# The experts' gate and up products of a gated cross-attention and expert layer, as one fp32 product each in place of three products of split operands

## The chip, the cores and the metric

The kernel runs on one core of one Trainium2 chip. The metric is the device time of one execution in microseconds (us). TensorE (PE in the profile) multiplies matrices, VectorE (DVE) and ScalarE (ACT) move results out of the accumulators and do elementwise work, GpSimd (POOL) does elementwise work and scatters rows by DMA, and SyncE's queue (SP) issues most of the loads and stores.

## The reference, cut to what matters

```python
# 16 batches of 256 tokens of 128 features; 1601 context rows each
x = x + tanh(g_xattn) * xattn(ctx, ctx, layernorm(x), ...)      # one head, softmax over 1601 rows
h = layernorm(x)                                                # 4096 tokens, 128 features
logits = einsum('td,ed->te', h, router_w)                       # 8 experts
score, top_idx = sigmoid(max(logits)), argmax(logits)
xs = h * score[:, None]
g = einsum('td,edf->etf', xs, expert_gate)                      # 128 -> 256
u = einsum('td,edf->etf', xs, expert_up)                        # 128 -> 256
eo = einsum('etf,efd->etd', silu(g) * u, expert_down)           # 256 -> 128
moe = einsum('te,etd->td', onehot(top_idx), eo)                 # each token keeps its own expert's row
shared = silu(h @ shared_gate) * (h @ shared_up) @ shared_down
out = x + tanh(g_ffn) * (moe + shared)
```

## The kernel before, in words

**Attention stage.** `over_batches` runs a software pipeline over 16 batches on each engine; the step of batch b also does later parts of batches b-1, b-2 and b-3. Every fp32 product of this stage is plain: the score products (L998), the transposes of the probabilities (L1008), and the products with the context rows (L1022). At the end of a batch's step the queue SP loads the context of a later batch (`load_context`).

**Splitting the weights.** In steps 4 to 12 of this stage the weights of the shared expert (step 4) and of the eight experts (steps 5 to 12) are loaded, 512 columns at a time (256 of gate, 256 of up), into one of two `w_raw` tiles (L299, L310). ScalarE's `split_high` (L532 to L536) copies each into the float32r tile `w_gu_hi`, and GpSimd's `split_low` (L409 to L415) writes the rest, `w_raw - w_gu_hi`, into the float32r tile `w_gu_lo`. SP waits for `w_gu_in` and `w_lo_ready` ahead of each expert's load. Each engine does the split as the last thing of its step.

**Shared expert.** After the attention stage, `shared_product` (L1114 to L1119) makes each 128 x 512 product of the shared expert out of three float32r products: high by high, high by low, low by high. The order of `gate`, `up` and `down` around the last routing steps is written out by hand.

**Item stage.** Tokens were scattered in DRAM by expert into tiles of 128 rows; a table gives the tile and the expert of each of NJ = 39 items. `over_items` runs a software pipeline of depth 2 over them: items 0 to 7 written out, items 8 to 31 in a loop of eight items a turn, the rest written out. In item m TensorE does, in this order: three float32r products for gate and up, 512 columns each (L1196 to L1198), two transposes of the hidden rows of item m-1 (L1211), the transpose of the sorted rows of item m+2 (L1171), and the two down products of item m-2 (L1224). For an item, ScalarE does Silu (L613), the copy of the turned hidden rows (L616) and `stage_high` (L604), which copies the turned tokens into `x_hi`. VectorE multiplies Silu by up (L936), and `stage_sorted` subtracts to get `x_lo` (L926) and keeps the row numbers (L927); then it keeps the down result (L942). GpSimd scatters each result by DMA (L476); SP loads the sorted rows four items ahead (L330), each as soon as the numbers of an earlier item are kept.

**Close.** TensorE goes on with the second half of the shared expert's groups while the scattered rows come back, and VectorE and GpSimd add them up for the stores.

Of the kernel before, what the change touches and what calls it, by code (L numbers as in the profile page):

```python
# [14 lines left out]
def flamingo_layer(nc, x, ctx_t, ctx_n, ctx_tail, weights, bias_row, expert_gu, expert_down, shared_gu, shared_down, out):  # L15
# [37 lines left out]
    with ctx:  # L53
# [3 lines left out]
        def pb(name, shape, dt=F32):  # L57
# [83 lines left out]

        w_gu_hi = sb("w_gu_hi", [128, 2 * FF * (E + 1)], F32R)
        w_gu_lo = sb("w_gu_lo", [128, 2 * FF * (E + 1)], F32R)
        w_raw = [sb(f"w_raw{i}", [128, 2 * FF]) for i in range(2)]
        w_down_shared = sb("w_down_shared", [128, FC * D])
# [4 lines left out]

        x_hi = [sb(f"x_hi{i}", [128, 128], F32R) for i in range(2)]
        x_lo = [sb(f"x_lo{i}", [128, 128], F32R) for i in range(2)]
        silu = [ctx_raw[0][:, i * FF:(i + 1) * FF] for i in range(2)]
# [30 lines left out]
                 "e_top_ready score_part score_ready xs_ready counted table_step table_ready "  # L184
                 "xn2_lo_ready w_down_in w_gu_in w_hi_ready w_lo_ready x_hi_ready x_lo_ready xs_turned gu_done silu_ready hid_ready hid_turned hid_t_ready down_done y_kept out_ready pool_out_ready stored "
                 "gate_done up_done wide_silu wide_hid wide_down wide_added").split()
# [39 lines left out]
        def starting(b):  # L226

            return type(b) is int and b == 0

        def splits(b):  # L230

            return type(b) is not int or b == 4

# [31 lines left out]
        def _(sp):  # L265
# [32 lines left out]
            load_context(4, 0)  # L298
            sp.dma_start(w_raw[0][:, :], shared_gu).then_inc(S["w_gu_in"], 16)  # L299
# [66 lines left out]
        def _(pool):  # L366
# [17 lines left out]

            pool.sem_inc(S["w_lo_ready"], 1)

            def number_rows():
# [20 lines left out]

            def split_low(n, par, e):  # L409

                cols = bass.ds(e * 2 * FF, 2 * FF)
                wait(pool, "w_hi_ready", n + 1)
                settle(pool)
                pool.tensor_tensor(w_gu_lo[:, cols], w_raw[par][:, :], w_gu_hi[:, cols].bitcast(F32),
                                   ALU.subtract).then_inc(S["w_lo_ready"], 1)  # L415

# [70 lines left out]
        def _(act):  # L487
# [43 lines left out]

            def split_high(n, par, e):  # L532
                cols = bass.ds(e * 2 * FF, 2 * FF)
                wait(act, "w_gu_in", 16 * n + 16)
                settle(act)
                act.activation(w_gu_hi[:, cols], w_raw[par][:, :], ACT.Copy).then_inc(S["w_hi_ready"], 1)  # L536

            def step(b, half, par, has):
# [58 lines left out]

            def stage_high(m, j):

                if type(m) is not int or m > 1:  # L600
                    wait(act, "gu_done", m - 1)
                wait(act, "xs_turned", m + 1)
                settle(act)
                act.activation(x_hi[j][:, :], ps_x[j][:, 0:128], ACT.Copy).then_inc(S["x_hi_ready"], 1)  # L604

            for m in range(2):
                stage_high(m, m)

            def item(m, group, k, has):
# [8 lines left out]
                if has(2):  # L618
                    stage_high(m + 2, j)

# [7 lines left out]
        def _(dve):  # L628
# [292 lines left out]

            def stage_sorted(m, j, k):

                wait(dve, "x_hi_ready", m + 1)
                settle(dve)
                dve.tensor_tensor(x_lo[j][:, :], ps_x[j][:, 0:128], x_hi[j][:, :].bitcast(F32), ALU.subtract).then_inc(S["x_lo_ready"], 1)  # L926
                dve.tensor_copy(numbers[:, bass.ds(m, 1)], x_sorted[k][:, D:D + 1]).then_inc(S["numbers_kept"], 1)  # L927

            for m in range(2):
                stage_sorted(m, m, m)  # L930

            def item(m, group, k, has):
# [4 lines left out]
                if has(2):  # L937
                    stage_sorted(m + 2, j, (k + 2) % DEPTH)
                if has(-2):
# [26 lines left out]
        def _(pe):  # L966
# [144 lines left out]
            pe.wait_ge(S["ld_ffn"], 16)  # L1111
            pe.wait_ge(S["w_lo_ready"], 2 + E)

            def shared_product(out_bank, g, column):  # L1114

                cols = slice(E * 2 * FF + column, E * 2 * FF + column + 128)
# [51 lines left out]
            def turn_sorted(m, k, group):  # L1168
                wait(pe, x_sorted_in[k], 16 * group + 16)
                wait(pe, "x_lo_ready", m - 1)  # L1170
                pe.transpose(ps_x[k % 2][:, 0:128], x_sorted[k][:, 0:D], ident[:, :]).then_inc(S["xs_turned"], 1)  # L1171
# [14 lines left out]
            def item(m, group, k, has):  # L1186
# [3 lines left out]
                if has(0):  # L1190
                    e = snapped[k] = weights(k)
                    wait(pe, "x_lo_ready", m + 1)
# [86 lines left out]
```

## Time and profile before

| | before |
|---|---|
| device time, three runs | median 380.53 us (380.06 to 381.42) |
| profiled execution | 380.98 us, of which the span is 379.3 us |
| TensorE matmul busy | 360.9 us, 95% |
| VectorE busy | 243.9 us, 64% |
| ScalarE busy | 181.3 us, 48% |
| GpSimd busy | 162.9 us, 43% |

The span is the stretch from the first instruction to the last; the device time holds the 1.7 us around it too. Busy time of matmuls counts their whole pipelined duration, so that neighbours overlap: the duration of one is longer than the place it takes in a stream. What a product takes of TensorE's stream is read from the start of one to the start of the next. A plain fp32 product stands in the trace as two matmul records (x2), a float32r one as a single record.

### The profile page before, as it was taken

Reading aid. Unit: us, or ns where it says so; the run is one execution under the profiler, and the core shown is the slowest. Engines: PE = TensorE matmul, PEld = TensorE weight load, DVE = VectorE, ACT = ScalarE, POOL = GpSimd, SP = SyncE. Lnnn points to the kernel's source line nnn. Section 1 sums busy time; section 2 is a strip of 40 time slices with the busy share of each in tenths; the row PEclk is TensorE's granted clock in tenths of the full one; section 3 lists DMA queues with packets and bytes.
Section 4 is the critical chain, followed back from the end, with each engine's and each line's share of the span. In section 5 each row is a group of like instructions: output and inputs, shape, how many; then the busy total and the mean of one; then the engine's idle time right before and its main releaser. Section 6 shows DMA issues by size and latency. Waiting matters only on the chain.

```text
span 379.3 us, 7956 instructions
## 1 busy us (share of the span) xinstructions
PE 360.9 (95%) x2040; PEld 286.6 (76%) x2041; DVE 243.9 (64%) x818; ACT 181.3 (48%) x436; POOL 162.9 (43%) x250
## 2 busy tenths in 40 slices
PE   7889999999999999999999999998994999999994
PEld 6567777777777877778787787877883887888783
DVE  2654757668676677766777667765584566666444
ACT  2345455554555545555456554462550454555320
POOL 6101203344535555355453544324571365666640
PEclk9999999999999999999999999999999899999999
DMA  6950431615336054261541614300412233232174
GB/s 221 379 139 8 168 102 73 223 24 199 122 95 215 13 202 125 90 214 24 190 135 80 188 41 149 100 2 15 127 56 55 60 84 84 84 83 76 50 279 166
DMA packets 22314, 44.95 MB, mean 119 GB/s; under 512 B 3024, under 2 KB 14944, under 8 KB 22032
## 3 DMA queue, kind: packets, MB, share of 16 engines
q1 hardware_dynamic: 19888, 39.70, 32.5%
q0 software_dynamic: 2400, 4.94, 3.9%
q8 instruction: 12, 0.20, 0.2%
q14 instruction: 14, 0.11, 0.1%
HBM read 36.87 MB, written 7.76 MB: 118 GB/s over the span
## 4 chain that ended last, share of the span: by engine, by line
PE 87%; DMA 3%; DVE 3%; issue 2%; ACT 2%; POOL 1%; SPq 1%; POOLq 0%; DVEq 0%; ACTq 0%
PE ps_o L1022 23%; PE ps_s L998 23%; PE ps_t L1008 12%; PE ps_t L1224 4%; PE ps_s L1196 3%; PE ps_s L1197 3%; PE ps_s L1198 2%; PE ps_t L1135 2%; PE ps_s L1211 2%; DMA row_in<-bias_row 2%; PE ps_o L1030 2%; PE ps_q L986 2%; PE ps_s L1117 2%; PE ps_s L1119 1%; PE ps_s L1118 1%
## 5 line engine op out<-in xcount | busy, mean ns | idle before, releaser
L998 PE MATMUL ps_s<-ctx_raw,q_t 128*128 128x512 f32 (+2 forms) x256 | 108.1, 506 | 2.9 <-ACT probs L505 2.6
L1022 PE MATMUL ps_o<-probs_t_all,ctx_rows_all 128*128 128x256 f32 (+1 forms) x416 | 99.2, 379 | 0.0
L1022 PEld LDWEIGHTS ps_o<-probs_t_all,ctx_rows_all 128*128 128x128 f32 (+1 forms) x416 | 76.5, 190 | 12.0
L662 DVE TENSOR_REDUCE mx<-ps_s 128x1 f32<-128x768 f32 x64 | 63.0, 986 | 22.6 <-PE ps_s L998 22.0
L512 ACT ACTIVATE probs_t_all<-ps_t 128x512 f32<-128x512 f32 x64 | 38.2, 597 | 78.5 <-PE ps_t L1008 78.5
L1008 PEld LDWEIGHTS ps_t<-ident,probs 128*128 128x128 f32 (+1 forms) x416 | 51.9, 141 | 30.6 <-issue 24.1
L505 ACT ACTIVATE probs<-ps_s,neg_max 128x768 f32<-128x768 f32 x64 | 59.0, 925 | 30.8 <-DVE neg_max L665 30.8
L1008 PE MATMUL ps_t<-ident,probs 128*128 128x128 f32 (+1 forms) x416 | 66.2, 273 | 0.2 <-ACT probs_t_all L512 0.2
L446 POOL DMA_INDIRECT sorted_x<-xs,row_new x32 | 33.1, 1035 | 52.6 <-DVE row_new L752 40.3
L476 POOL DMA_INDIRECT token_y<-probs,numbers x39 | 37.4, 959 | 34.3 <-DVE probs L942 19.6
L998 PEld LDWEIGHTS ps_s<-ctx_raw,q_t 128*128 128x128 f32 x256 | 40.0, 191 | 5.2 <-issue 2.9
L613 ACT ACTIVATE ctx_raw<-ps_s 128x256 f32<-128x256 f32 x39 | 14.9, 383 | 28.9 <-PE ps_s L1198 28.2
L398 POOL TENSOR_SCALAR mv<-mv 128x2 f32<-128x2 f32 x16 | 3.5, 218 | 55.6 <-DVE mv L641 55.5
L936 DVE TENSOR_TENSOR ctx_raw<-ps_s,ctx_raw 128x256 f32<-128x256 f32 x39 | 16.6, 424 | 15.7 <-ACT ctx_raw L613 15.7
L686 DVE SCALAR_TENSOR_TENSOR X<-ps_o,den_inv,X 128x128 f32<-128x128 f32 (+1 forms) x32 | 9.8, 346 | 26.2 <-PE ps_o L1030 26.2
L1224 PE MATMUL ps_t<-ctx_rows_all,ctx_raw 128*128 x156 | 24.2, 277 | 0.0
L672 DVE COPY probs_t_all<-ps_t 128x512 f32<-128x512 f32 x32 | 21.8, 680 | 0.0
L1224 PEld LDWEIGHTS ps_t<-ctx_rows_all,ctx_raw 128*128 128x128 f32 x156 | 20.5, 191 | 0.6 <-issue 0.2
L648 DVE TENSOR_SCALAR xn<-X,mv,rstd 128x128 f32<-128x128 f32 (+1 forms) x32 | 9.6, 344 | 17.2 <-POOL rstd L400 17.2
L1196 PE MATMUL ps_s<-w_gu_hi,x_hi 128*128 x39 | 19.4, 498 | 0.7 <-DVE ctx_raw L936 0.7
L420 POOL TENSOR_TENSOR X<-X,b_vo 128x256 f32<-128x256 f32 (+1 forms) x16 | 11.6, 725 | 14.2 <-DVE xn L648 12.3
L1135 PE MATMUL ps_t<-w_down_shared,ctx_raw 128*128 128x128 f32 x96 | 14.4, 279 | 3.0 <-DVE probs_t_all L880 2.8
(152 smaller groups left out, 594.3 us busy)
## 6 DMA issues: line engine op xcount, KB each, us to landing
ctx_raw<-ctx_t SPq DMA_DIRECT2D x16, 800.5 KB, 6.2
ctx_rows_all<-ctx_n SPq DMA_DIRECT2D x16, 768.0 KB
probs<-sorted_x SPq DMA_DIRECT2D x39, 64.5 KB, 1.8
w_raw<-expert_gu SPq DMA_DIRECT2D x8, 256.0 KB, 4.8
probs_t_all<-token_y SPq DMA_DIRECT2D x2, 1024.0 KB, 6.3
out<-X SPq DMA_DIRECT2D x8, 256.0 KB, 2.3
X<-x SPq DMA_DIRECT2D x1, 1792.0 KB, 15.1
token_y<-probs,numbers POOLq DMA_INDIRECT x39, 2.2
```

The source lines that it names most:

```text
L446: pool.indirect_dma_start(sorted_x[:, :], bass.IndirectOffsetOnAxis(row_new[par][:, t:t + 1], 0), xs[par][:, t, :], None).then_inc(scatter ...
L476: pool.indirect_dma_start(token_y[:, :], bass.IndirectOffsetOnAxis(numbers[:, j:j + 1], 0), y_sorted[j % DEPTH][:, :], None).then_inc(y_ou ...
L505: act.activation(probs[t][:, lo:hi], ps_s[:, 2 * BANK * k:2 * BANK * k + hi - lo], ACT.Exp, bias=neg_max[:, t:t + 1], accum_out=den[:, par ...
L512: act.activation(probs_t[par][:, 4 * g:4 * g + 4, t, :], ps_t[0][:, :].rearrange("p (c q) -> p c q", c=4), ACT.Copy).then_inc(S["pt_act"], 1)
L662: dve.tensor_reduce(mx[:, t, k:k + 1], ps_s[:, 2 * BANK * k:2 * BANK * k + hi - lo], AX.X, ALU.max, negate=True).then_inc(S["max_part"], 1)
L672: dve.tensor_copy(probs_t[par][:, 4:8, t, :], ps_t[1][:, :].rearrange("p (c q) -> p c q", c=4)).then_inc(S["pt_dve"], 1)
L998: pe.matmul(ps_s[:, k * BANK:k * BANK + cols.stop - cols.start], q_t[par][:, t * 128:(t + 1) * 128], ctx_raw[par][:, cols], start=True, st ...
L1008: last = pe.transpose(ps_t[g % 2][0:n, (c % 4) * 128:(c % 4 + 1) * 128], probs[t][:, c * 128:c * 128 + n], ident[:, :])
L1022: last = pe.matmul(ps_o[:, 0:T * 128], ctx_rows[par][0:n, c, :], probs_t[par][0:n, c, :, :].rearrange("p t q -> p (t q)"), start=(c == 0), ...
L1135: last = pe.matmul(ps_y[g % 2][:, n * D:(n + 1) * D], hid_wide[g % 2][c][:, n * 128:(n + 1) * 128], w_down_shared[:, c * D:(c + 1) * D], s ...
L1196: pe.matmul(ps_gu[j], x_hi[j][:, :], w_gu_hi[:, cols], start=True, stop=False)
L1224: last = pe.matmul(ps_y[j][:, 0:D], hid_t[j][:, c, :], w_down[:, bass.ds((e * FC + c) * D, D)], start=(c == 0), stop=(c == FC - 1))
```

## The change

The experts' weights are loaded unsplit, each into its own columns of a standing fp32 tile `w_gu` of all eight experts, and are no longer split. Only the shared expert keeps its split, from a single `w_raw`, with one-expert tiles `w_gu_hi` and `w_gu_lo`. SP issues the experts' loads without the two waits. In the item stage the turned tokens are copied once into an fp32 tile `x_t` (`keep_sorted`, on ScalarE), VectorE only keeps the numbers (`keep_numbers`), and gate and up are one plain fp32 product of `x_t` and `w_gu`. TensorE waits for all the experts' loads ahead of the item stage. The shared expert's products are not changed.

```diff
-        w_gu_hi = sb("w_gu_hi", [128, 2 * FF * (E + 1)], F32R)
-        w_gu_lo = sb("w_gu_lo", [128, 2 * FF * (E + 1)], F32R)
-        w_raw = [sb(f"w_raw{i}", [128, 2 * FF]) for i in range(2)]
+        w_gu = sb("w_gu", [128, 2 * FF * E])
+        w_gu_hi = sb("w_gu_hi", [128, 2 * FF], F32R)
+        w_gu_lo = sb("w_gu_lo", [128, 2 * FF], F32R)
+        w_raw = sb("w_raw", [128, 2 * FF])
...
-        x_hi = [sb(f"x_hi{i}", [128, 128], F32R) for i in range(2)]
-        x_lo = [sb(f"x_lo{i}", [128, 128], F32R) for i in range(2)]
+        x_t = [sb(f"x_t{i}", [128, 128]) for i in range(2)]
...
                     load_context(e + 5, 1 - k)
-                    wait(sp, "w_gu_in", 16 * e + 16)
-                    settle(sp)
-                    wait(sp, "w_lo_ready", e + 1)
-                    settle(sp)
-                    sp.dma_start(w_raw[1 - k][:, :], expert_gu[:, e, :]).then_inc(S["w_gu_in"], 16)
+                    sp.dma_start(w_gu[:, bass.ds(e * 2 * FF, 2 * FF)], expert_gu[:, e, :]).then_inc(S["w_gu_in"], 16)
...
-                if splits(b):
-                    split_low(b - 4, par, b - 5 if type(b) is not int else E)
+                if type(b) is int and b == 4:
+                    split_low()
...
-                if splits(b):
-                    split_high(b - 4, par, b - 5 if type(b) is not int else E)
+                if type(b) is int and b == 4:
+                    split_high()
...
-            def stage_high(m, j):
+            def keep_sorted(m, j):
...
-                act.activation(x_hi[j][:, :], ps_x[j][:, 0:128], ACT.Copy).then_inc(S["x_hi_ready"], 1)
+                act.activation(x_t[j][:, :], ps_x[j][:, 0:128], ACT.Copy).then_inc(S["x_t_ready"], 1)
...
-                wait(dve, "x_hi_ready", m + 1)
+                wait(dve, "xs_turned", m + 1)
                 settle(dve)
-                dve.tensor_tensor(x_lo[j][:, :], ps_x[j][:, 0:128], x_hi[j][:, :].bitcast(F32), ALU.subtract).then_inc(S["x_lo_ready"], 1)
                 dve.tensor_copy(numbers[:, bass.ds(m, 1)], x_sorted[k][:, D:D + 1]).then_inc(S["numbers_kept"], 1)
...
-            pe.wait_ge(S["w_lo_ready"], 2 + E)
+            pe.wait_ge(S["w_lo_ready"], 1)
...
-                    pe.matmul(ps_gu[j], x_hi[j][:, :], w_gu_hi[:, cols], start=True, stop=False)
-                    pe.matmul(ps_gu[j], x_hi[j][:, :], w_gu_lo[:, cols], start=False, stop=False)
-                    pe.matmul(ps_gu[j], x_lo[j][:, :], w_gu_hi[:, cols], start=False, stop=True).then_inc(S["gu_done"], 1)
+                    pe.matmul(ps_gu[j], x_t[j][:, :], w_gu[:, cols], start=True, stop=True).then_inc(S["gu_done"], 1)
...
             pe.wait_ge(S["w_down_in"], 16)
+            pe.wait_ge(S["w_gu_in"], 16 * E)
```

## Rows read from the trace of the kernel before

**Rows 1.** Busy time of each engine by stretch (second number), clock, DMA

```profile
core 0: us, PE busy (x) PEld busy (x) DVE busy (x) ACT busy (x) POOL busy (x), PEclk, DMA share, GB/s
20.00:252.00 232.00, 230.58 (x1235) 178.51 (x1233) 158.15 (x528) 122.48 (x271) 94.95 (x153) 1.00 0.36 118
292.00:353.00 61.00, 60.03 (x374) 50.51 (x375) 39.30 (x152) 31.59 (x113) 32.99 (x35) 0.97 0.29 78
```

**Rows 2.** Timeline of TensorE, once a batch: start, duration, engine, line

```profile
34.34 0.59 PE L986 MATMUL ps_q<-xn_t,m_qk 128*128 128x256 f32 x2
...
222.66 0.59 PE L986 MATMUL ps_q<-xn_t,m_qk 128*128 128x256 f32 x2
238.35 0.59 PE L986 MATMUL ps_q<-xn_t,m_qk 128*128 128x256 f32 x2
```

**Rows 3.** Instructions on the tile w_raw: ns min/median/max, first and last start

```profile
L536 ACT ACTIVATE w_gu_hi<-w_raw x9: 621/621/631, 84.0 to 209.6; 128x512 f32 x8, 128x512 fp32r<-128x512 f32 x1
L414 POOL TENSOR_TENSOR w_gu_lo<-w_raw,w_gu_hi x9: 1271/1284/1287, 85.4 to 211.1; 128x512 f32 x8, 128x512 fp32r<-128x512 f32 x1
L310 SPq DMA_DIRECT2D w_raw<-expert_gu x8: 333/340/343, 85.3 to 195.1; - x8
```

**Rows 4.** Timeline of TensorE, one item of the item stage

```profile
302.08 0.61 PE L1224 MATMUL ps_t<-ctx_rows_all,ctx_raw 128*128 x4
302.44 0.47 PE L1196 MATMUL ps_s<-w_gu_hi,x_hi 128*128 x1
302.76 0.39 PE L1197 MATMUL ps_s<-w_gu_lo,x_hi 128*128 x1
302.99 0.39 PE L1198 MATMUL ps_s<-w_gu_hi,x_lo 128*128 x1
303.22 0.38 PE L1211 MATMUL ps_s<-ident,ctx_raw 128*128 128x128 f32 x2
303.44 0.27 PE L1171 MATMUL ps_q<-ident,probs 128*128 128x128 f32 x1
303.55 0.61 PE L1224 MATMUL ps_t<-ctx_rows_all,ctx_raw 128*128 x4
303.91 0.48 PE L1196 MATMUL ps_s<-w_gu_hi,x_hi 128*128 x1
```

**Rows 5.** Timeline of TensorE in the attention stage, plain fp32 products

```profile
164.63 1.02 PE L998 MATMUL ps_s<-ctx_raw,q_t 128*128 128x512 f32 x2
165.49 0.60 PE L1008 MATMUL ps_t<-ident,probs 128*128 128x128 f32 x4
165.92 0.44 PE L998 MATMUL ps_s<-ctx_raw,q_t 128*128 128x321 f32 x1
```

**Rows 6.** Instructions of line 1196: ns min/median/max, first and last start

```profile
L1196 PE MATMUL ps_s<-w_gu_hi,x_hi x39: 475/478/789, 292.6 to 352.2; 128*128 x39
```

**Rows 7.** Timeline around four late items, idle before in brackets

```profile
315.62 0.14 PEld L1171 LDWEIGHTS ps_q<-ident,probs 128*128 128x128 f32 x1 [0.21 <-DMA probs<-sorted_x]
316.49 0.49 PE L1196 MATMUL ps_s<-w_gu_hi,x_hi 128*128 x1
318.56 0.19 PEld L1196 LDWEIGHTS ps_s<-w_gu_hi,x_hi 128*128 128x128 f32 x1 [0.52 <-issue]
331.11 0.19 PEld L1196 LDWEIGHTS ps_s<-w_gu_hi,x_hi 128*128 128x128 f32 x1 [0.51 <-issue]
```

**Rows 8.** Timeline of TensorE, early items

```profile
294.35 0.63 PE L1197 MATMUL ps_s<-w_gu_lo,x_hi 128*128 x1
294.77 0.63 PE L1198 MATMUL ps_s<-w_gu_hi,x_lo 128*128 x1
296.69 0.42 PE L1198 MATMUL ps_s<-w_gu_hi,x_lo 128*128 x1
```

**Rows 9.** Costliest groups from 291 to 353: busy us, mean ns, idle before

```profile
L476 POOL DMA_INDIRECT token_y<-probs,numbers x35 | 33.6, 959 | 33.1 <-DVE probs L942 19.6 <-issue 13.5
L936 DVE TENSOR_TENSOR ctx_raw<-ps_s,ctx_raw 128x256 f32<-128x256 f32 x38 | 16.1, 424 | 15.0 <-ACT ctx_raw L613 15.0
L613 ACT ACTIVATE ctx_raw<-ps_s 128x256 f32<-128x256 f32 x38 | 14.6, 383 | 28.2 <-PE ps_s L1198 27.5 <-issue 0.7
L926 DVE TENSOR_TENSOR x_lo<-ps_q,x_hi 128x128 fp32r<-128x128 f32 x20 | 5.8, 292 | 4.6 <-ACT x_hi L604 2.3
```

More of the change, by code:

```diff
@@ L184, in flamingo_layer @@
                  "e_top_ready score_part score_ready xs_ready counted table_step table_ready "
-                 "xn2_lo_ready w_down_in w_gu_in w_hi_ready w_lo_ready x_hi_ready x_lo_ready xs_turned gu_done silu_ready hid_ready hid_turned hid_t_ready down_done y_kept out_ready pool_out_ready stored "
+                 "xn2_lo_ready w_down_in w_raw_in w_gu_in w_hi_ready w_lo_ready x_t_ready xs_turned gu_done silu_ready hid_ready hid_turned hid_t_ready down_done y_kept out_ready pool_out_ready stored "
                  "gate_done up_done wide_silu wide_hid wide_down wide_added").split()
@@ L228, in starting @@
             return type(b) is int and b == 0
-        def splits(b):
-            return type(b) is not int or b == 4
         def over_items(eng, count, step):
@@ L298, in _ @@
             load_context(4, 0)
-            sp.dma_start(w_raw[0][:, :], shared_gu).then_inc(S["w_gu_in"], 16)
+            sp.dma_start(w_raw[:, :], shared_gu).then_inc(S["w_raw_in"], 16)
             sp.dma_start(w_down_shared[:, :].rearrange("f (c d) -> f c d", c=FC),
@@ L383, in _ @@
                                pattern=[[1, 128]], channel_multiplier=-1).then_inc(S["matrix_ready"], 1)
-            pool.sem_inc(S["w_lo_ready"], 1)
             def number_rows():
@@ L407, in reciprocal_std2, with split_low @@
                 pool.tensor_tensor(rstd2[:, par, :], mv2[:, par, :, 1], powers[:, 0, :], ALU.pow).then_inc(S["rstd2_ready"], 1)
[L409 to L415, printed above, removed]
+            def split_low():
+                pool.wait_ge(S["w_hi_ready"], 1)
+                pool.tensor_tensor(w_gu_lo[:, :], w_raw[:, :], w_gu_hi[:, :].bitcast(F32), ALU.subtract).then_inc(S["w_lo_ready"], 1)
             def add_bias(b):
@@ L530, in exp_top, with split_high @@
                 act.activation(e_top[:, par, :], top[:, par, :], ACT.Exp, scale=-1.0).then_inc(S["e_top_ready"], 1)
[L532 to L536, printed above, removed]
+            def split_high():
+                act.wait_ge(S["w_raw_in"], 16)
+                act.activation(w_gu_hi[:, :], w_raw[:, :], ACT.Copy).then_inc(S["w_hi_ready"], 1)
             def step(b, half, par, has):
@@ L603, in stage_high @@
                 settle(act)
-                act.activation(x_hi[j][:, :], ps_x[j][:, 0:128], ACT.Copy).then_inc(S["x_hi_ready"], 1)
+                act.activation(x_t[j][:, :], ps_x[j][:, 0:128], ACT.Copy).then_inc(S["x_t_ready"], 1)
             for m in range(2):
-                stage_high(m, m)
+                keep_sorted(m, m)
             def item(m, group, k, has):
@@ L618, in item @@
                 if has(2):
-                    stage_high(m + 2, j)
+                    keep_sorted(m + 2, j)
             over_items(act, NJ, item)
@@ L920, in _, with keep_numbers @@
             add_shared(FIRST - 1)
-            def stage_sorted(m, j, k):
-                wait(dve, "x_hi_ready", m + 1)
+            def keep_numbers(m, k):
+                wait(dve, "xs_turned", m + 1)
                 settle(dve)
-                dve.tensor_tensor(x_lo[j][:, :], ps_x[j][:, 0:128], x_hi[j][:, :].bitcast(F32), ALU.subtract).then_inc(S["x_lo_ready"], 1)
                 dve.tensor_copy(numbers[:, bass.ds(m, 1)], x_sorted[k][:, D:D + 1]).then_inc(S["numbers_kept"], 1)
             for m in range(2):
-                stage_sorted(m, m, m)
+                keep_numbers(m, m)
             def item(m, group, k, has):
@@ L937, in item @@
                 if has(2):
-                    stage_sorted(m + 2, j, (k + 2) % DEPTH)
+                    keep_numbers(m + 2, (k + 2) % DEPTH)
                 if has(-2):
@@ L1111, in _ @@
             pe.wait_ge(S["ld_ffn"], 16)
-            pe.wait_ge(S["w_lo_ready"], 2 + E)
+            pe.wait_ge(S["w_lo_ready"], 1)
             def shared_product(out_bank, g, column):
-                cols = slice(E * 2 * FF + column, E * 2 * FF + column + 128)
+                cols = slice(column, column + 128)
                 pe.matmul(out_bank, w_gu_hi[:, cols], tokens(xn2_hi, g), start=True, stop=False)
@@ L1169, in turn_sorted @@
                 wait(pe, x_sorted_in[k], 16 * group + 16)
-                wait(pe, "x_lo_ready", m - 1)
+                wait(pe, "x_t_ready", m - 1)
                 pe.transpose(ps_x[k % 2][:, 0:128], x_sorted[k][:, 0:D], ident[:, :]).then_inc(S["xs_turned"], 1)
@@ L1191, in item @@
                     e = snapped[k] = weights(k)
-                    wait(pe, "x_lo_ready", m + 1)
+                    wait(pe, "x_t_ready", m + 1)
                     wait(pe, "hid_ready", m - 1)
```

## Prediction

> **What bounds the kernel now.** First I read the busy time by stretch. In the attention stage TensorE is busy for 230.6 of 232 us, in the item stage for 60.0 of 61 us, and no other engine reaches 70% of either [rows 1]. So in both stages a cost counts only if it lengthens TensorE's stream or stops it. A full busy share doesn't prove a full stream, since durations overlap; so I went on to the timeline and worked with the distances between starts.
>
> In the attention stage one product that occurs once a batch gives the beat: 13 beats from 34.34 to 238.35 us are 204.0 us, 15.69 us each; the last one alone, 222.66 to 238.35, is 15.69 us too [rows 2]. The splits of the weights start from 84.0 to 211.1 us [rows 3], so most of the 13 beats hold one and the last holds none. The beat is the same. The attention stage doesn't feel the splits.
>
> In the item stage one item shows how full the stream is. The four down records from 302.08 on take 0.11 us each (as the four before the next item do, starting 0.11 us after the single transpose at 303.44), so they hand over at about 302.52, although the next item's first product is recorded from 302.44. From there the three float32r products end where the transposes start, at 303.22: 0.70 us, 0.23 each, which is also the distance of L1197 from L1198. Two transposes are 0.22, one is 0.11, four down records 0.44. That is 0.70 + 0.77 = 1.47 us, and the next item does start 1.47 us after this one [rows 4]. So there is no gap: such an item is as long as its TensorE work.
>
> Over the stage the 39 items start from 292.6 to 352.2 us, 38 distances of 1.57 us [rows 6]. That is 0.10 us above 1.47, in all 59.6 - 38 x 1.47 = 3.7 us of loss. It lies at a few places. At two turns of the item loop TensorE's weight load sat idle for 0.52 and 0.51 us for "issue", and one transpose waited 0.21 us for its sorted rows and its item's successor came late [rows 7]. Early on, records last 0.63 us where 0.39 is usual, and start 0.42 us apart in place of 0.23 [rows 8, 4]: TensorE at the lower of its two clock levels (1.2 GHz in place of 2.4), after the idle stretch ahead of the items; the granted clock of the stage is 0.97 for that reason [rows 1]. From just before 294.35 to about 296.7, some 2.6 us, half the work is done: that costs 1.3 us of the 3.7.
>
> **The change part by part.** *Splits out of the attention stage.* Eight ScalarE copies of 0.62 us and eight GpSimd subtractions of 1.28 us go [rows 3]. Their cover is TensorE's full stream; beats with and without them are equal [rows 2], so I price this at 0. If the cover were gone it would be at most 8 x 0.62 = 5.0 us of gain; equal beats exclude it.
>
> *SP without the two waits, loads straight into `w_gu`.* The same eight loads of the same bytes; the first is issued at 85.3 us and the last at 195.1 [rows 3]. They stand behind `load_context`, which is paced by TensorE itself, and the split they waited for had ended about a beat earlier. What is queued behind them is the next context load, equally paced. They leave at the same times: 0. The new wait for all eight ahead of the items comes some 90 us after the last load: 0.
>
> *VectorE loses `x_lo`, ScalarE's copy stays.* 39 x 0.29 us leave VectorE, 11.4 us [rows 9]. They lie beside the products: `x_lo` of an item is made about two items ahead of its use, and VectorE is busy for 39.3 of 61 us [rows 1]. Price 0 while TensorE is full. The numbers are kept sooner, so SP loads sorted rows sooner; that helps only the rare late row, below.
>
> *Three float32r products become one plain fp32 product.* This is the term that counts. The trace has that very form, 128x128 stationary by 512 columns in fp32, in the score products: start at 164.63, the next work at 165.49, so 0.86 us for its two records. The following four transpose records take 0.43 us, 0.11 each, as in the item stage, so the neighbours are comparable [rows 5, 4]. The three products took 0.70 us. The difference is +0.16 us an item. 39 items x 0.16 = +6.4 us (0.163 unrounded, from 0.43 a record). Nothing hides it: the stream was full, and after the change it is full with 0.86 + 0.77 = 1.63 us. The bound from below for this term is nothing less than 0.14 (0.85 against 0.71, by the last digit of the rows), from above 0.18: 5.5 to 7.0 us.
>
> Does a slower engine take over at 1.63? ScalarE's and VectorE's chain for a hidden tile is 0.38 + 0.42 us [rows 9] plus hand-overs, and it must fit beside the next gate-and-up product and what stands around it in the item: it gets 0.16 us more room. GpSimd's scatter takes 0.96 us and some 0.5 of issue, 1.5 us an item [rows 9]: it fits in 1.63 more easily than it fitted in 1.47. So none does.
>
> *What is given back.* The late places have an origin outside TensorE, and TensorE's queue now holds 0.16 us more work while that goes on. I take back 0.16 at the four borders of the item loop (entry, two turns, exit), 0.15 at the first sorted tiles, where TensorE waits for DMA anyway, and some 0.15 at later late rows: 0.9 us. Bounds: nothing, if the instruction supply is late relative to the last product; and 2.4 us, all of the 3.7 that is not clock. The clock term I leave: if the slow stretch is the same length of time, it loses as much work as now.
>
> Could a whole plain product cost only 0.43 us, the time of one of its records? The row says no: both records are needed for one product of 512 columns, and the next work starts 0.86 us after the first [rows 5]. The Trainium skill has a rule that could be read the other way: Perfetto Trace Analysis, Engine Utilization, halves (not quarters) TensorE's output rate for its FP32_LOW_HIGH case; by that rule the sum would be that of rival E below, and the trace doesn't agree with that reading.
>
> **Sum.** 380.98 us (span 379.3 and 1.7 around it) + 6.4 - 0.9 = 386.5 us for such an execution. The profiled execution lies 0.45 us above the median of the runs shown, so the median should be at 386.0 us, +5.5 us or 1.4%.
>
> **The rivals.** *A, all lateness is absorbed:* the loop borders and late rows vanish in the longer items. +6.4 - 2.4 = +4.0 us, 384.5. For it: SP and VectorE get freer. Against: the borders are idle for "issue", and a longer product early in an item does little for instructions that come at its end.
>
> *B, the slow clock lasts longer or comes again:* its stretch of 2.6 us [rows 8] is doubled. Another 1.3 us: +5.5 + 1.3 = +6.8, 387.3, and 388.0 without the part given back. For it: TensorE's idle time ahead of the items stays as it is. Against: the fp32 product keeps it as busy as before.
>
> *C, weight loads bound the item loop (the faster side):* per item there are three loads for gate and up and seven others; one of three goes. A load lasts 0.19 us [rows 7]; if those loads stood in the path, taking one away and adding no column time that counts would give 39 x 0.19 = -7.4 us, 373.1. It decides from the point where a load costs the stream more than the 0.16 us that the columns add. For it: loads are busy for 50.5 of 61 us [rows 1]. Against: 4 down records with a load each pass in 0.44 us [rows 4], so a load takes less than 0.11 us of the stream, and it hides under a product of 0.23.
> For this mechanism speaks the Trainium skill too, Perfetto Trace Analysis, Identifying the Most-Contended Engine: judge TensorE by the busy share of LDWEIGHTS, not by that of matmuls. The share in the trace is 83% in this stage and would fall.
>
> *D, no difference that can be measured:* some price of the split operands unseen here, on VectorE or in the attention stage, gives the 5.5 us back. Equal beats speak against it [rows 2]; 380.5.
>
> *E, a plain product at half rate:* 512 columns in 0.43 us, so each item 0.70 - 0.43 = 0.27 us shorter, -10.5 us, 370.0. For it: a single record takes 0.43 [rows 5]. Against: it never comes alone for 512 columns.
>
> **How the numbers follow.** Chances: forecast 0.75, A 0.10, B 0.09, C 0.02, E 0.01, D 0.03. The forecast's own range is 384.6 to 387.6: 5.5 to 7.0 less 0 to 1.4 us. With A at its lower side (5.5 - 2.4 = +3.1) and B at its upper, and run scatter, I give 383.6 to 388.0; less than 2 in 10 is left out. A measurement of this kernel can tell about 0.3% (1.1 us) from no change. Forecast, A and B are all slower by more: 0.94; D is the same, 0.03; C and E faster, 0.03.
>
> **What the next profile would show.** The gate-and-up line as two records an item, followed by the transposes 0.86 us after the down records' end; undisturbed items 1.63 us apart; first to last item about 65 us in place of 59.6; the attention beat still 15.69 us and the first item still at about 292.6; VectorE less busy by 11 us, ScalarE by 5, GpSimd by 10. I would be wrong if an fp32 product next to short ones took other than 0.86 us, if the items' distance were set by something else (then TensorE's gaps would show in each item), or if the beat of the attention stage moved.

## The result and the profile after

The changed kernel takes 384.84 us (median of 4, 384.43 to 385.13); the kernel before, measured beside it, 380.98 us. The medians differ by +3.9 us; the ratio is 1.0094, 95% interval 1.0071 to 1.0118, which is +3.6 us (2.7 to 4.5): slower. The forecast was 386.0, +5.5 us, range 383.6 to 388.0. The direction and the main term came as forecast; the amount given back was larger than I had priced, and the time came out near rival A's 384.5. The time was missed by 1.2 us and the change by 1.6 or more, because the kernel before came out 0.45 us higher beside it than in the runs that the forecast started from: that the time looks nearer is luck.

The page of the changed kernel, its span and first part (engine, busy us, share, instructions):

```profile
span 382.9 us, 7709 instructions
PE 365.3 (95%) x2001; PEld 278.6 (73%) x2002; DVE 234.0 (61%) x779; ACT 176.9 (46%) x428; POOL 152.6 (40%) x242
```

VectorE is 9.9 us less busy, ScalarE 4.4 and GpSimd 10.3, and the kernel is slower all the same. Next, the busy time of the item stage in the same stretch as in [rows 1]:

```profile
292.00:353.00 61.00, 60.94 (x317) 40.14 (x318) 27.59 (x107) 29.95 (x108) 31.45 (x33) 0.97 0.28 75
```

Weight loads (second number after the stretch) fall from 50.5 to 40.1 us and VectorE from 39.3 to 27.6, while TensorE's matmul row goes from 60.0 to 60.9. (The stretch holds about 36 items now and 39 before, so part of each fall is fewer items.) The beat of the attention stage, TensorE's timeline as in [rows 2]:

```profile
34.28 0.60 PE L970 MATMUL ps_q<-xn_t,m_qk 128*128 128x256 f32 x2
...
238.30 0.59 PE L970 MATMUL ps_q<-xn_t,m_qk 128*128 128x256 f32 x2
```

13 beats in 204.0 us, as before: the splits that left this stage were worth nothing in it. One undisturbed item of the item stage, TensorE's timeline, beside [rows 4]:

```profile
305.92 0.61 PE L1206 MATMUL ps_t<-ctx_rows_all,ctx_raw 128*128 x4
306.37 1.02 PE L1180 MATMUL ps_s<-w_gu,x_t 128*128 x2
307.23 0.38 PE L1193 MATMUL ps_s<-ident,ctx_raw 128*128 128x128 f32 x2
307.45 0.27 PE L1155 MATMUL ps_q<-ident,probs 128*128 128x128 f32 x1
307.56 0.61 PE L1206 MATMUL ps_t<-ctx_rows_all,ctx_raw 128*128 x4
```

The two records of the plain product take 306.37 to 307.23, 0.86 us, where the three float32r products took 0.70. The next item starts at 308.01, 1.64 us on. All that came as forecast. And the place where the kernel before lost most, the first turn of TensorE's item loop (there the item after the turn came 2.1 us after its predecessor, at 318.56 after 316.49, [rows 7]):

```profile
317.82 1.02 PE L1180 MATMUL ps_s<-w_gu,x_t 128*128 x2
...
319.59 1.12 PE L1180 MATMUL ps_s<-w_gu,x_t 128*128 x2
...
321.33 0.59 PE L1180 MATMUL ps_s<-w_gu,x_t 128*128 x1
```

Now the distances are 1.77 and 1.74, only 0.13 and 0.10 above 1.64. Most of the loss at that turn has gone.

**Where the 3.6 us of the span went.** Here and below, the distances are those between the starts of the items' first gate-and-up product in each version's profile. The first item starts at 292.37 in place of 292.56: -0.2. From the first to the last item's start it is 63.35 in place of 59.64 us: +3.7. From the last item's start to the end of the span it is 27.2 in place of 27.1: +0.1. So all of it lies in the items. There 38 distances of +0.165 us make +6.3; hence 2.6 us came back (from 59.6 the prediction expected about 65).

To see where, I split each stage in two. The first five distances hold the low clock and the first sorted tiles. For the 33 distances from item 5 to item 38 I subtract 33 times the work of one item on TensorE; I call what is left the excess. (The last distance lacks a transpose, 0.11 us, in every version, so each excess is too low by 0.1, alike.) Before: item 5 starts at 300.95, item 38 at 352.20; 51.25 - 33 x 1.47 = 2.7 us. After: 301.47 and 355.72; 54.25 - 33 x 1.635 = 0.3 us. So 2.4 us of the 2.6 lie there, and the first five distances account for 0.1 (8.39 and 9.10 us, 1.0 and 0.9 above five whole items' work; the first two items do less than a whole item's work, in both kernels).

### The profile page after: what moved, and what is told of

Its sections match the earlier page's. It is cut to its first block, busy times and chain, and to the rows that moved or that the text cites. A ratio compares the mean times of both kernels' runs of the same rounds, so it can differ in the third digit from the quotient of the medians.

```text
span 382.9 us, 7709 instructions
## 1 busy us (share of the span) xinstructions
PE 365.3 (95%) x2001; PEld 278.6 (73%) x2002; DVE 234.0 (61%) x779; ACT 176.9 (46%) x428; POOL 152.6 (40%) x242
## 4 chain that ended last, share of the span: by engine, by line
PE 88%; DMA 3%; DVE 2%; issue 2%; ACT 2%; POOL 1%; SPq 1%; POOLq 0%; DVEq 0%; ACTq 0%
PE ps_o L1006 23%; PE ps_s L982 22%; PE ps_t L992 12%; PE ps_s L1180 9%; PE ps_t L1206 5%; PE ps_t L1119 2%; PE ps_s L1193 2%; PE ps_o L1014 2%; DMA row_in<-bias_row 2%; PE ps_q L970 2%; PE ps_s L1101 2%; PE ps_s L1103 1%; PE ps_s L1102 1%; PE ps_q L1038 1%; PE ps_q L1030 1%
## 5 line engine op out<-in xcount | busy, mean ns | idle before, releaser
L1180 PE MATMUL ps_s<-w_gu,x_t 128*128 x78 | 41.7, 617 | 0.0
L1193 PEld LDWEIGHTS ps_s<-ident,ctx_raw 128*128 128x128 f32 x78 | 11.2, 143 | 21.1 <-issue 13.7
L388 POOL TENSOR_SCALAR mv<-mv 128x2 f32<-128x2 f32 x16 | 3.5, 219 | 56.8 <-DVE mv L626 56.7
L395 POOL TENSOR_SCALAR mv<-mv 128x2 f32<-128x2 f32 x16 | 3.5, 218 | 39.0 <-DVE mv L686 39.0
```

What stands on the lines that cost most here:

```text
L1180: pe.matmul(ps_gu[j], x_t[j][:, :], w_gu[:, cols], start=True, stop=True).then_inc(S["gu_done"], 1)
L1193: last = pe.transpose(ps_ht[1 - j][:, c * 128:(c + 1) * 128], hid[1 - j][:, c * 128:(c + 1) * 128], ident[:, :])
```

## The experiments

Three theories of what gave the 2.4 us back. Theory 1: the late places of the item loop are TensorE's instructions coming late, and the change lets fewer of them into an item. Theory 2: they were VectorE's `x_lo` and the late row numbers. Theory 3: whatever comes late, a longer product leaves it more room. Each experiment was profiled and timed beside the kernel before, whose median was 380.97 us beside the first four, 381.60 beside the next four and 381.36 or 381.35 beside the rest. So versions of different sets are compared by their ratios, and an expected time is held against the ratio where that matters.

**halves** (the changed kernel)

```diff
-                    pe.matmul(ps_gu[j], x_t[j][:, :], w_gu[:, cols], start=True, stop=True).then_inc(S["gu_done"], 1)
+                    pe.matmul(ps_gu[j][:, 0:FF], x_t[j][:, :], w_gu[:, bass.ds(e * 2 * FF, FF)], start=True, stop=True)
+                    pe.matmul(ps_gu[j][:, FF:2 * FF], x_t[j][:, :], w_gu[:, bass.ds(e * 2 * FF + FF, FF)], start=True, stop=True).then_inc(S["gu_done"], 1)
```

> The changed kernel, with the plain product cut in two of 256 columns: the same columns, four matmul records of 0.22 us in place of two of 0.43, two more weight loads. Theory 1 (the late places of the item loop are TensorE's instruction supply, and the change gave them back by having fewer instructions in an item): the losses at the turns of the loop come back, undisturbed items stay at 1.64 us, first to last item 64.0 to 65.5 us in place of 63.35, time 385.5 to 387. Theory 2 (they were the wait for VectorE's x_lo and the late row numbers): 384.8, nothing moves. Theory 3 (any longer product gives room, however many instructions): 384.8, nothing moves.

385.15 us (ratio to before 1.0108, 1.0081 to 1.0135); first to last item 63.5 us; excess 0.6 in place of 0.3 us. One item in TensorE's timeline:

```profile
310.73 0.60 PE L1179 MATMUL ps_s<-w_gu,x_t 128*128 x2
311.16 0.60 PE L1180 MATMUL ps_s<-w_gu,x_t 128*128 x2
311.59 0.38 PE L1193 MATMUL ps_s<-ident,ctx_raw 128*128 128x128 f32 x2
```

Four records and four loads pass in the same 0.86 us as two did. Two more weight loads an item cost the stream nothing, which refutes the mechanism of rival C. The time lies between the two expectations and, with the intervals overlapping, can't be told from the changed kernel's; in the profile more instructions bring back only 0.3 us at this item length, about half of it at the two turns.

**rest_back** (the changed kernel)

```diff
-                wait(dve, "xs_turned", m + 1)
+                wait(dve, "x_t_ready", m + 1)
                 settle(dve)
+                dve.tensor_tensor(x_rest[k % 2][:, :], ps_x[k % 2][:, 0:128], x_t[k % 2][:, :], ALU.subtract).then_inc(S["x_rest_ready"], 1)
...
-                wait(pe, "x_t_ready", m - 1)
+                wait(pe, "x_rest_ready", m - 1)
...
-                    wait(pe, "x_t_ready", m + 1)
+                    wait(pe, "x_rest_ready", m + 1)
```

> The changed kernel, but VectorE again subtracts the copied rows from the turned ones (the result is used by nobody), keeps the numbers only after ScalarE's copy, and TensorE waits for the subtraction. Theory 2: the 2.5 us that the change gave back are lost again, time 386.5 to 387.5. Theories 1 and 3: no instruction of TensorE changes, 384.8, first to last item 63.35 us.

385.61 us (1.0131, 1.0098 to 1.0165). Its first to last item is 63.3 us and its excess 0.5 us: the subtraction and its waits are back and the items are as fast. The time is not the 384.8 that theories 1 and 3 gave: all four runs, from 385.52 on, are above the highest of the changed kernel, 385.13. The profile has that difference elsewhere. The span is 1.0 us longer and the first item starts 1.0 us later, at 293.39, and the product that gives the beat of the attention stage is already 0.95 us later than the 34.28 of the changed kernel, ahead of anything that this edit changes in the work:

```profile
35.23 0.59 PE L972 MATMUL ps_q<-xn_t,m_qk 128*128 128x256 f32 x2
```

Why the start is later is open. For the items Theory 2 falls in the changed kernel.

**no_rest** (the kernel before; the low part of the tokens is left out of the result)

```diff
-                wait(dve, "x_hi_ready", m + 1)
+                wait(dve, "xs_turned", m + 1)
                 settle(dve)
-                dve.tensor_tensor(x_lo[j][:, :], ps_x[j][:, 0:128], x_hi[j][:, :].bitcast(F32), ALU.subtract).then_inc(S["x_lo_ready"], 1)
...
-                    pe.matmul(ps_gu[j], x_lo[j][:, :], w_gu_hi[:, cols], start=False, stop=True).then_inc(S["gu_done"], 1)
+                    pe.matmul(ps_gu[j], x_hi[j][:, :], w_gu_hi[:, cols], start=False, stop=True).then_inc(S["gu_done"], 1)
```

> The kernel before without VectorE's x_lo: the third float32r product uses x_hi again (that part of the result is left out), numbers are kept right after the transpose. TensorE's instructions are the same. Theory 2: the late places go, first to last item 57 to 57.5 us in place of 59.6, time 378 to 379. Theories 1 and 3: no change beyond 0.3 us, 380.5 to 381.0.

380.54 us (0.9994, 0.9975 to 1.0014): no difference. Its excess is 2.0 us where before had 2.7, and it lacks one late item of the profile of before, but the three losses at turns and exit of the loop stand (2.08, 2.02 and 1.75 us). Theory 2 falls here too, as a cause of more than 0.7 us; for 0.7 us it is not excluded.

**before_written_out** (the kernel before; `over_items` gets an argument that leaves the loop out, used by TensorE alone)

```diff
-            looped = max(0, (count - 2) // DEPTH - first) // 2 * 2
+            looped = max(0, (count - 2) // DEPTH - first) // 2 * 2 if loop else 0
...
-            over_items(pe, NJ, item)
+            over_items(pe, NJ, item, loop=False)
```

> The kernel before with TensorE's items all written out, no loop on TensorE for them; the other engines keep their loops. Theory 1: the losses at entry, turns and exit (0.13 + 0.6 + 0.7 + 0.4 us) go, first to last item about 57.8 us, time 378.7 to 379.5. Theories 2 and 3: the loop of TensorE isn't the cause, 380.5 to 381.0. The price of straight-line code may be other late instructions; then gains and losses lie at other items.

379.22 us (0.9957, 0.9940 to 0.9975), first to last item 57.4 us, excess 0.7 us. Of the 2.7 us that the kernel before lost from item 5 on, 2.0 go with TensorE's loop; its entry, turns and exit alone are 0.13 + 0.61 + 0.70 + 0.41 = 1.85 us.

**after_written_out** is the same edit of the changed kernel.

> The changed kernel with TensorE's items all written out. In the kernel before this took 2.3 us off the items and 1.7 us off the time. If the change had already hidden these turns, 0.4 us at most is left (0.25 and 0.17 us at two turns): 384.4 to 384.9. Against the kernel before with its items written out, the change then costs nearer the whole +6.4 us: 5.2 us or more. If the turns cost the same in both, 383.1.

385.46 us, ratio to before 1.0093 (1.0060 to 1.0125), the same as the changed kernel's. Its items from the fourth on are 1.63 to 1.64 us apart without exception, excess 0 (-0.1). So in the changed kernel the loop had 0.3 to 0.4 us left to cost. Its profiled execution lost more than that at the low clock: busy time, then granted clock, by stretch:

```profile
292.00:300.00 8.00, 7.33 (x19) 3.78 (x20) 1.60 (x7) 2.81 (x10) 0.00 (x0) 0.56 0.18 47
300.00:310.00 10.00, 10.00 (x56) 6.68 (x55) 4.63 (x20) 5.06 (x19) 5.51 (x6) 1.00 0.26 73
```

The clock is 0.56 in the stretch where the changed kernel's profile had 0.79. Written out against written out, by the two ratios to the kernel before (the two were timed in different sets), the change costs 1.0093 / 0.9957 = 1.0137, or 5.2 us. With the two intervals that is about 3.8 to 6.6 us, so the times alone can't tell it from the 3.9 us with the loop. The starts of the items can: from item 5 to item 38 the change costs 53.84 - 49.19 = 4.65 us written out and 54.25 - 51.25 = 3.0 with the loop, where the product's term alone is 33 x 0.165 = 5.4.

**narrow** (the changed kernel; the last 96 columns of up are left out)

```diff
-                    cols = bass.ds(e * 2 * FF, 2 * FF)
-                    pe.matmul(ps_gu[j], x_t[j][:, :], w_gu[:, cols], start=True, stop=True).then_inc(S["gu_done"], 1)
+                    cols = bass.ds(e * 2 * FF, 416)
+                    pe.matmul(ps_gu[j][:, 0:416], x_t[j][:, :], w_gu[:, cols], start=True, stop=True).then_inc(S["gu_done"], 1)
```

> The changed kernel with the plain product made over 416 of the 512 columns (the last 96 columns of up are left out), so that its two records should take 0.70 us, as the three float32r products did, and an item 1.47 us. If room is what counts (theory 3: the lateness at the turns is hidden by a longer product), the losses of the kernel before come back: first to last item 59 to 60 us, time 380.5 to 381.5. If it is the form of the product (fewer instructions and loads on TensorE, or the lighter VectorE), they stay away: first to last item about 57.2 us, time 378 to 379.

380.12 us (0.9956, 0.9929 to 0.9982). A plain product of about the time of the three float32r ones, TensorE's timeline:

```profile
310.59 0.86 PE L1180 MATMUL ps_s<-w_gu,x_t 128*128 x2
311.30 0.38 PE L1193 MATMUL ps_s<-ident,ctx_raw 128*128 128x128 f32 x2
```

With 0.71 us for the product the excess is 1.7 us: between before (2.7) and after (0.3). Neither expectation held alone. From the first to the last item it is 57.4 us, which the form's expectation gave (57.2), but 1.2 us of what it saves there against the kernel before lie in the first five distances, 7.18 us in place of 8.39, which had the full clock in this execution. The ratio, taken of 380.97, is 379.3 us, between the two expected times. At the same room the changed form loses 1.0 us less in items 5 to 38; the other 1.4 us of the 2.4 are room. And had the plain product taken 0.71 us, the change would have made the kernel faster, by 0.4% (0.2 to 0.7).

**four_products** (the kernel before)

```diff
                     pe.matmul(ps_gu[j], x_hi[j][:, :], w_gu_lo[:, cols], start=False, stop=False)
+                    pe.matmul(ps_gu[j], x_lo[j][:, :], w_gu_lo[:, cols], start=False, stop=False)
```

> The kernel before with a fourth float32r product an item, x_lo by w_gu_lo: 0.93 us in place of 0.70, an item 1.70 us, and more instructions than any other version. Theory 3 (room): the losses shrink to those of the changed kernel or less, first to last item 65.5 to 66.3 us, time about 380.97 + 39 x 0.23 - 2.5 = 387.5. If the form with fewer instructions is needed: the losses stay at 3.7 us or grow, first to last item over 68 us, time 390 or more.

386.93 us (1.0146, 1.0080 to 1.0212). Four float32r products, TensorE's timeline:

```profile
316.49 0.48 PE L1196 MATMUL ps_s<-w_gu_hi,x_hi 128*128 x1
316.81 0.40 PE L1197 MATMUL ps_s<-w_gu_lo,x_hi 128*128 x1
317.04 0.39 PE L1198 MATMUL ps_s<-w_gu_lo,x_lo 128*128 x1
317.27 0.39 PE L1199 MATMUL ps_s<-w_gu_hi,x_lo 128*128 x1
317.50 0.38 PE L1212 MATMUL ps_s<-ident,ctx_raw 128*128 128x128 f32 x2
```

An item is 1.70 us, and the excess is 0.2 us with the old form, all of VectorE's work and the loop: its two turns lose 0.10 us each where the kernel before lost 0.61 and 0.70. From the first to the last item it is 64.4 us, below the expected 65.5 to 66.3, as this execution had the full clock in its first items (8.06 us for the first five distances). The interval of the time is wide; the starts of the items decide here. Room alone hides the lateness: theory 3.

**two_products** (the kernel before; `x_hi` by `w_gu_lo` is left out)

```diff
-                    pe.matmul(ps_gu[j], x_hi[j][:, :], w_gu_lo[:, cols], start=False, stop=False)
```

> The kernel before with two of the three float32r products an item (x_hi by w_gu_lo is left out): TensorE's work is 1.47 - 0.23 = 1.24 us an item. If room is what hides lateness, less room shows more of it: the excess over 1.24 us an item grows beyond the 2.7 us of the kernel before (items 5 to 38), and GpSimd's 1.27 us an item becomes a floor; distance about 1.3 us, time 376 to 377.5. If lateness doesn't depend on room: 1.24 us an item, 372.0.

376.55 us (0.9874, 0.9844 to 0.9903). The work of an item falls by 0.23 us, to 1.24, which would be 9.1 us for 39; only some 4.8 us arrive. The excess has grown to 6.0 us (item 5 at 300.39, item 38 at 347.33). Lateness shows everywhere now: the distances alternate between about 1.26 and 1.39 to 1.54 us. A wait for VectorE appears in TensorE's weight-load row:

```profile
321.64 0.40 PE L1197 MATMUL ps_s<-w_gu_hi,x_lo 128*128 x1
321.78 0.25 PEld L1210 LDWEIGHTS ps_s<-ident,ctx_raw 128*128 128x128 f32 x2 [0.18 <-DVE ctx_raw L936]
321.88 0.38 PE L1210 MATMUL ps_s<-ident,ctx_raw 128*128 128x128 f32 x2
```

It does not show that the chain of Silu and multiplication holds TensorE. The product before that load starts at 321.64 and the one after it at 321.88, 0.24 us on, so the stream lost nothing to it; and the changed kernel, whose items are undisturbed, has more of this wait. The first row is the changed kernel's, the second that of two_products (waits from 300 to 347 us: total, times, longest):

```profile
PEld ps_s L1193 <- DVE ctx_raw L920: 4.5, 19, 0.2
```

```profile
PEld ps_s L1210 <- DVE ctx_raw L936: 1.2, 6, 0.2
```

What holds the items of two_products at 1.42 us on average is not shown.

**narrow_halves** (narrow, cut in two of 208 columns)

```diff
-                    pe.matmul(ps_gu[j][:, 0:416], x_t[j][:, :], w_gu[:, cols], start=True, stop=True).then_inc(S["gu_done"], 1)
+                    pe.matmul(ps_gu[j][:, 0:208], x_t[j][:, :], w_gu[:, bass.ds(e * 2 * FF, 208)], start=True, stop=True)
+                    pe.matmul(ps_gu[j][:, 208:416], x_t[j][:, :], w_gu[:, bass.ds(e * 2 * FF + 208, 208)], start=True, stop=True).then_inc(S["gu_done"], 1)
```

> The narrow version (416 of the 512 columns; the last 96 of up are left out) with its plain product cut in two of 208 columns: the room of the kernel before (1.47 us an item), the lighter VectorE of the changed one, and four records and four loads for the product. The narrow version lost 1.7 us in items 5 to 38, the kernel before 2.7. If the number of TensorE's instructions makes that difference of 1.0 us, this one loses 2.5 us or more and takes 381 or more; if it doesn't, 1.5 to 2.0 us, and 380.1 as narrow.

380.80 us (0.9988, 0.9977 to 0.9999), excess 2.3 us (item 5 at 301.27, item 38 at 352.12; 50.85 - 48.5). It lies between the two expectations, nearer to the first: more instructions on TensorE bring back 0.6 us when there is little room, and 0.3 us when there is more (halves). The times point the same way (ratio 0.9988 against narrow's 0.9956), though the ends of the two intervals overlap. Theory 1 holds for that part.

**splits_back** (the changed kernel; the eight splits go to tiles that nobody reads, and SP waits as before)

```diff
+                if type(b) is not int:
+                    cols = bass.ds((b - 5) * 2 * FF, 2 * FF)
+                    wait(act, "w_gu_in", 16 * (b - 4) + 16)
+                    settle(act)
+                    act.activation(junk_hi[:, cols], w_gu[:, cols], ACT.Copy).then_inc(S["junk_ready"], 1)
...
+                    pool.tensor_tensor(junk_lo[:, cols], w_gu[:, cols], junk_hi[:, cols].bitcast(F32), ALU.subtract).then_inc(S["junk_done"], 1)
...
+                    wait(sp, "w_gu_in", 16 * e + 16)
+                    settle(sp)
+                    wait(sp, "junk_done", e + 1)
+                    settle(sp)
```

> The changed kernel with the eight experts' splits put back in the attention stage, results used by nobody, and with SP's two waits ahead of each load. As predicted (TensorE's stream covers them): the beat of the attention stage stays at 15.70 us, no difference to the changed kernel, 384.4 to 385.2. A rival in which the splits cost something there: up to 1 us longer, visible as a longer beat.

385.44 us, ratio to before 1.0099 (1.0066 to 1.0132), against 1.0094 for the changed kernel: no difference that can be told. Once a batch, TensorE's timeline:

```profile
36.65 0.59 PE L988 MATMUL ps_q<-xn_t,m_qk 128*128 128x256 f32 x2
...
240.66 0.60 PE L988 MATMUL ps_q<-xn_t,m_qk 128*128 128x256 f32 x2
```

13 beats in 204.0 us with the splits, as without.

**before_filled** and **before_best** put 30 small products on either side of the last down product ahead of the items; before_best also has TensorE's items written out.

```diff
+            idle(ps_o, 30)
             down(FIRST - 1)
+            idle(ps_o, 30)
```

> The kernel before with 30 small bf16 products (128 columns, nobody reads them) on either side of the last down product ahead of the items, so that TensorE isn't idle for 2 us twice. If the low granted clock of the first items (0.79 from 292 to 300 us) comes from that idle time, it stays at 1.00, the first five distances lose at most 0.3 us in place of 1.0, and the time is 379.7 to 380.3. If it doesn't come from it, or the small products come in the way of the sorted rows, 381 or more.

380.46 us (0.9973, 0.9959 to 0.9987).

> The kernel before with TensorE's items written out and with the small products ahead of the items: 1.7 us from the turns and 1.0 us from the clock, time 378.0 to 378.8. If the two are not independent, or written-out code and clock work against each other, 379 or more.

378.91 us (0.9929, 0.9905 to 0.9953): the fastest version that computes the whole reference, faster than both kernels. Beside the kernel before in the same set, before_filled saves 1.0 us, as expected, and before_best 2.7. Stretch 292 to 300 us of before_filled, then of before_best (busy of TensorE, its loads, VectorE, ScalarE, GpSimd, then the clock):

```profile
292.00:300.00 8.00, 6.72 (x46) 4.65 (x44) 3.45 (x15) 2.76 (x10) 0.00 (x0) 1.00 0.22 51
```

```profile
292.00:300.00 8.00, 6.21 (x39) 4.65 (x36) 2.35 (x10) 2.07 (x7) 0.00 (x0) 0.79 0.21 50
```

The same filling, once with the full clock and once with the low one. With the full clock the first five distances of before_filled take 7.29 us in place of 8.39, the 1.0 us that was expected. That its profile is still long, the longest of its twelve runs, comes from the start: its beat product starts at 36.76 us in place of 34.34, after a clock of 0.91 in the first 20 us where the kernel before had 1.00. The profile of before_best is the longest of its runs too.

The mean clock over the span, recorded for every run, tells more than the two profiles. No run of the kernel before or of any version without the filling is above 0.996. Four of the twelve runs of before_filled, at 379.6 to 380.4 us, and three of the seven of before_best, at 378.2 to 378.9, have 1.000: no low stretch at all. The runs of before_filled at 0.995 or 0.996 take 380.2 us and more, 380.8 in the median against 380.0. So the filling does keep the clock up, in some executions and not in others, and that is worth about 0.8 us to them. Narrow and four_products, without filling, had 1.00 from 292 to 300 us too, but 0.86 from 280 to 292, where TensorE waits anyway.

The excess of items 5 to 38 beside the room, worked out from the starts as above. Each is of one execution. Three pairs run the same items in this stretch and show how well the measure repeats: before and before_filled 2.7 and 2.5, before_written_out and before_best 0.7 and 0.7, after and splits_back 0.3 and 0.3.

| version | item work, us | form of the product | excess, us |
|---|---|---|---|
| two_products | 1.24 | 2 float32r | 6.0 |
| before | 1.47 | 3 float32r | 2.7 |
| before_filled | 1.47 | 3 float32r | 2.5 |
| narrow_halves | 1.47 | 4 fp32 records | 2.3 |
| no_rest | 1.47 | 3 float32r, no subtraction | 2.0 |
| narrow | 1.47 | 2 fp32 records | 1.7 |
| before_written_out, before_best | 1.47 | 3 float32r, no loop on TensorE | 0.7 |
| halves | 1.635 | 4 fp32 records | 0.6 |
| rest_back | 1.635 | 2 fp32 records, with the subtraction | 0.5 |
| after, splits_back | 1.635 | 2 fp32 records | 0.3 |
| after_written_out | 1.635 | 2 fp32 records, no loop on TensorE | -0.1 |
| four_products | 1.70 | 4 float32r | 0.2 |

## Why the prediction was right, point by point, and where it was off

**TensorE's stream bounds both stages: right.** VectorE, ScalarE and GpSimd lost 24.6 us of work together and the time rose. The Trainium skill, Perfetto Trace Analysis, Identifying the Most-Contended Engine, would have one judge TensorE by the busy share of LDWEIGHTS, together with the share of peak arithmetic: here that busy share fell (50.5 to 40.1 us of 61) in a stage that got longer, and the two loads that halves added cost nothing. For this stage the distance between starts was the reading that held. No other engine took over at 1.635 us an item. GpSimd's 1.5 us an item in the prediction was too high, since it counted idle time: in two_products scatters start 1.26 us apart.

**Attention stage at 0: right.** 13 beats take 204.0 us before, after and with the splits put back.

**Three float32r products against one plain: right.** 0.70 and 0.86 us, item 1.47 and 1.635. The score product of the attention stage, a row of another stage with the same form and size, gave the exact price. Rival E (a plain product at half rate) is out: both records follow each other for 0.86 us, so the trace does not agree with the half rate for FP32_LOW_HIGH of the Trainium skill, Perfetto Trace Analysis, Engine Utilization, if it is read as the rate of a whole fp32 product; against float32r (0.23 us) it is nearer a quarter.

**What is given back: the step that was mis-sized.** I took back 0.9 us, 0.16 at each place; it was 2.4 us in items 5 to 38 and 0.1 to 0.2 ahead of them, which is more even than my upper bound of 2.4. That bound rested on a loss of 3.7 us of which 1.3 were clock, and both were counted too low: the first two items and the last distance hold 1.2 us less work than whole items, so the loss was 4.9, and a granted clock of 0.79 over the 8 us from 292 on is 1.7 us of lost work. The excess isn't a few fixed delays from which 0.16 is taken. It falls steeply with room: 6.0, 2.7 and 0.2 us at 1.24, 1.47 and 1.70 us of work with float32r products. Also the form matters where room is short: 1.0 us from before to narrow. More instructions for TensorE are worth 0.6 of it (narrow_halves), the subtraction on VectorE up to 0.7 (no_rest); with an excess that repeats to about 0.2, their shares can't be told more exactly. That the loss is tied to TensorE's own item loop is shown by before_written_out, which removes 2.0 of the 2.7 us. With the loop gone, the change costs 4.65 us over items 5 to 38 where the term alone is 5.4, nearer to the forecast than with it. Why 0.165 us of room removes more than 0.165 at a turn (0.61 and 0.70 before at the two turns; 0.23 and 0.16 after, the next item's lateness counted in) is not shown; nor is what in the instruction path is late, as the profile says only "issue".

**Rivals.** A (all lateness absorbed) is nearly what happened: +4.0 forecast by it, +3.9 measured by the medians and +3.6 by the ratio, with 0.3 to 0.4 us of lateness left. I gave it 0.10 because I held "a longer product early in an item does little for instructions that come at its end" for an argument; four_products refutes it. B isn't seen in the changed kernel's profile: the granted clock from 292 to 300 is 0.79 in both, and the first five distances hold 1.0 and 0.9 us over whole items. It did happen in the profile of after_written_out (0.56). C falls by the time and by halves. D falls by the time.

## What to carry to other kernels

Price the replaced instructions by the distance between starts of the same form elsewhere in the trace, not by their durations or busy shares; here that gave 0.86 us, as measured. Then ask how much lateness the old stream shows, and expect a lengthened stream to swallow most of it and a shortened one to show more: of +6.4 us only 3.9 arrived, and of -9.1 us only 4.8. Work taken off engines that aren't on the path brought no measurable time here (no_rest, splits_back).

## What the runs showed of the hardware that was not expected

A loop on TensorE's instruction stream has a price when the stream has little slack: written out, the kernel before gained 0.43% (1.6 us for four borders and some late items), while the changed kernel gained nothing measurable. The low granted clock around the start of the items is at a place that moves: 0.79 to 0.81 or 0.56 from 292 to 300 us in most profiles, 0.86 from 280 to 292 and 1.00 after it in narrow and four_products, and in neither stretch in before_filled. Profiles of the same items differ by about 1 us there: the first five distances take 8.39 us in before and 7.29 in before_filled. Small products in TensorE's waits ahead of the items kept the clock at 1.000 over the whole span in 7 of 19 runs, and no run without them reached that.
